# Layer-norm work moved into the first edge pass, and the two whole layer norms split in halves, in a four-layer GNN kernel

## What was changed

In the first pass, beside the edge tiles of group i, block i-1 of the sums is now copied out of `acc`, turned by one more matmul, added to x, summed over its features and centred (DVE, five small operations on at most 65 x 128), and squared with a row sum on ScalarE. x is loaded at the start of the pass instead of after the second chunk. After the pass `last_block_and_scales` does the same for block 48 and works out the degree scales and the reciprocal deviations for all nodes; the reciprocal deviation is folded into the first dense scale, and x itself is multiplied by it in the dense block, ahead of the output bias. The middle and the last layer norm become `layer_norm_by_halves`, in which ScalarE squares one half while VectorE centres the other, and the output is stored in two halves. The branch on `fast` now comes right after the first pass; its other side, not taken here, keeps the old order.

```diff
+TURN = LATE + 5
+NORMED = 13
...
+            def square(i):
+                j = i - 1
+                act.wait_ge(norm.centred, i)
+                act.activation(m.tmp[:, 4, :], x_flat[:, bass.ds(j * D, D)], ACT.Square, accum_out=m.st[1][:, bass.ds(j, 1)])
+
...
                 for v in range(GROUP):
+                    if k and v == 13:
+                        square(i)
...
                 wait(pe, added, g - 2)
+                if u == TURN and not (isinstance(i, int) and i == 0):
+                    pe.wait_ge(norm.taken, i)
+                    nc.tensor.matmul(m.ps[:, u % 3, P:P + D + 1], taken_sums, m.ident[0:D + 1, 0:D + 1], start=True, stop=True)
                 nc.tensor.matmul(m.ps[0:D + 1, u % 3, 0:P], feat[:, u, :], onehot[:, u, :], start=True,
                                  stop=True).then_inc(summed, 1)
...
+            def chain(i, u):
+                j = i - 1
+                g = i * RING0 + u
+                rows, total = x_flat[:, bass.ds(j * D, D)], m.st[0][:, bass.ds(j, 1)]
+                if u == LATE + 2:
+                    wait(dve, added, g)
+                    dve.tensor_copy(taken_sums, m.acc[0:D + 1, bass.ds(j * P, P)]).then_inc(norm.taken, 1)
+                    dve.wait_ge(norm.taken, i)
+                if u == TURN:
+                    dve.wait_ge(summed, g + 1)
+                    dve.tensor_copy(m.deg[:, bass.ds(j, 1)], m.ps[:, u % 3, P + D:P + D + 1])
+                    dve.tensor_tensor(rows, rows, m.ps[:, u % 3, P:P + D], ALU.add).then_inc(norm.placed, 1)
+                if u == TURN + 2:
+                    dve.wait_ge(norm.placed, i)
+                    dve.tensor_reduce(total, rows, axis=AX.X, op=ALU.add).then_inc(norm.totalled, 1)
+                if u == TURN + 4:
+                    dve.wait_ge(norm.totalled, i)
+                    dve.scalar_tensor_tensor(rows, total.broadcast_to([P, D]), -1.0 / D, rows, op0=ALU.mult, op1=ALU.add
+                                             ).then_inc(norm.centred, 1)
+
...
+                        if not (isinstance(i, int) and i == 0):
+                            chain(i, u)
                         add(i, u, bases[u % THIRD])
...
             iteration(0)
+            dve.wait_ge(m.loaded, m.loads + 16)
             with dve.Fori(1, last) as i:
                 iteration(i)
...
+            sp.wait_ge(bank_turned, len(banks))
+            sp.dma_start(m.x[:], x_rows).then_inc(m.loaded, 16)
             for c in range(NC):
                 sp.wait_ge(kept, GROUP * min(PER * c + PER, NB))
                 words = PER * NB * P // 4 if c + 1 < NC else NB * P // 4
                 sp.dma_start(counts[c], m.ring_words[:, c % 2, 0:words]).then_inc(stored[c % 2], 16)
-                if c == 1:
-                    sp.dma_start(m.x[:], x_rows).then_inc(m.loaded, 16)
...
         dve.wait_ge(s.united, groups0 + NC)
+        dve.tensor_tensor(m.x[:], m.x[:], per_node(m.st[2]), ALU.mult).then_inc(m.norm.step, 1)
+        dve.wait_ge(m.norm.step, NORMED + 1)
         dve.tensor_tensor(m.x[:], m.x[:], per_feature(m.bout[:]), ALU.add)
...
+def layer_norm_by_halves(nc, m, update, out_dram=None):
+
+    total, variance, rstd = m.st
+    worked, rooted, stored, stored0 = m.norm.step, m.norm.rooted, m.stored[0], m.stores[0]
+    worked0, rooted0 = NORMED + 1 + 14 * m.norm.runs, 4 + 4 * m.norm.runs
+    m.norm.runs += 1
+    m.stores[0] += 0 if out_dram is None else 48
+    halves = [slice(0, NB // 2), slice(NB // 2, NB)]
+    updated, totalled, centred, squared, varied, inverted, scaled = [1, 2], [3, 4], [5, 6], [7, 9], [8, 10], [11, 13], [12, 14]
+
+    def over(t, h):
+        n = halves[h].stop - halves[h].start
+        return t[:, halves[h]].unsqueeze(2).broadcast_to([P, n, D])
+
+    def x(h):
+        return m.x[:, halves[h], :]
+
+    with nc.Block() as block:
+        @block.vector
+        def _(dve):
+            for h in range(2):
+                if update is not None:
+                    dve.tensor_tensor(x(h), x(h), update[:, halves[h], :], ALU.add).then_inc(worked, 1)
+                else:
+                    dve.nop().then_inc(worked, 1)
+            for h in range(2):
+                dve.wait_ge(worked, worked0 + updated[h])
+                dve.tensor_reduce(total[:, halves[h]], x(h), axis=AX.X, op=ALU.add).then_inc(worked, 1)
+            for h in range(2):
+                dve.wait_ge(worked, worked0 + totalled[h])
+                dve.scalar_tensor_tensor(x(h), over(total, h), -1.0 / D, x(h), op0=ALU.mult, op1=ALU.add).then_inc(worked, 1)
+            for h in range(2):
+                dve.wait_ge(rooted, rooted0 + 1 + h)
+                dve.tensor_reduce(total[:, halves[h]], m.tmp[:, halves[h], :], axis=AX.X, op=ALU.add).then_inc(worked, 1)
+                dve.wait_ge(worked, worked0 + squared[h])
+                dve.tensor_scalar(variance[:, halves[h]], total[:, halves[h]], 1.0 / D, EPS, ALU.mult, ALU.add).then_inc(worked, 1)
+            for h in range(2):
+                dve.wait_ge(rooted, rooted0 + 3 + h)
+                dve.reciprocal(rstd[:, halves[h]], rstd[:, halves[h]]).then_inc(worked, 1)
+                dve.wait_ge(worked, worked0 + inverted[h])
+                dve.tensor_tensor(x(h), x(h), over(rstd, h), ALU.mult).then_inc(worked, 1)
+
+        @block.scalar
+        def _(act):
+            for h in range(2):
+                act.wait_ge(worked, worked0 + centred[h])
+                act.activation(m.tmp[:, halves[h], :], x(h), ACT.Square).then_inc(rooted, 1)
+            for h in range(2):
+                act.wait_ge(worked, worked0 + varied[h])
+                act.activation(rstd[:, halves[h]], variance[:, halves[h]], ACT.Sqrt).then_inc(rooted, 1)
+
+        if out_dram is not None:
+            @block.sync
+            def _(sp):
+                full, mid = N // P, NB // 2
+                by_block = out_dram[0:full * P, :].rearrange("(b p) d -> p b d", p=P)
+                sp.wait_ge(worked, worked0 + scaled[0])
+                sp.dma_start(by_block[:, 0:mid, :], m.x[:, 0:mid, :]).then_inc(stored, 16)
+                sp.wait_ge(worked, worked0 + scaled[1])
+                sp.dma_start(by_block[:, mid:full, :], m.x[:, mid:full, :]).then_inc(stored, 16)
+                sp.dma_start(out_dram[full * P:N, :], m.x[0:N - full * P, full, :]).then_inc(stored, 16)
+                sp.wait_ge(stored, stored0 + 48)
+
+def last_block_and_scales(nc, m, counts, attr):
+
+    step, turned, rooted = m.norm.step, m.norm.turned_last, m.norm.rooted
+    j = NB - 1
+    taken, rows, total = m.tmp.rearrange("p b d -> p (b d)")[0:D + 1, 0:P], m.x[:, j, :], m.st[0][:, j:j + 1]
+    plus, most, plus_root, most_root, most_unit, variance, deviation = (m.tmp[:, 8 + k, 0:NB] for k in range(7))
+    with nc.Block() as block:
+        @block.sync
+        def _(sp):
+            sp.dma_start(m.ring_words[:, 0, :], counts[0]).then_inc(m.dense.arrived[0], 16)
+            sp.dma_start(m.attr[:], attr).then_inc(m.loaded, 16)
+
+        @block.tensor
+        def _(pe):
+            pe.wait_ge(step, 1)
+            nc.tensor.matmul(m.ps[:, 0, 0:D + 1], taken, m.ident[0:D + 1, 0:D + 1], start=True, stop=True).then_inc(turned, 1)
+
+        @block.scalar
+        def _(act):
+            act.wait_ge(step, 6)
+            act.activation(plus_root, plus, ACT.Sqrt).then_inc(rooted, 1)
+            act.activation(most_root, most, ACT.Sqrt).then_inc(rooted, 1)
+            act.wait_ge(step, 7)
+            act.activation(m.tmp[:, 4, :], rows, ACT.Square, accum_out=m.st[1][:, j:j + 1]).then_inc(rooted, 1)
+            act.wait_ge(step, 8)
+            act.activation(deviation, variance, ACT.Sqrt).then_inc(rooted, 1)
+
+        @block.vector
+        def _(dve):
+            dve.tensor_copy(taken, m.acc[0:D + 1, j * P:(j + 1) * P]).then_inc(step, 1)
+            dve.wait_ge(turned, 1)
+            dve.tensor_tensor(rows, rows, m.ps[:, 0, 0:D], ALU.add).then_inc(step, 1)
+            dve.tensor_copy(m.deg[:, j:j + 1], m.ps[:, 0, D:D + 1]).then_inc(step, 1)
+            dve.wait_ge(step, 2)
+            dve.tensor_reduce(total, rows, axis=AX.X, op=ALU.add).then_inc(step, 1)
+            dve.wait_ge(step, 3)
+            dve.tensor_scalar(plus, m.deg[:], 1.0, None, ALU.add).then_inc(step, 1)
+            dve.tensor_scalar(most, m.deg[:], 1.0, None, ALU.max).then_inc(step, 1)
+            dve.wait_ge(step, 4)
+            dve.scalar_tensor_tensor(rows, total.broadcast_to([P, D]), -1.0 / D, rows, op0=ALU.mult, op1=ALU.add
+                                     ).then_inc(step, 1)
+            dve.wait_ge(rooted, 3)
+            dve.tensor_scalar(variance, m.st[1][:], 1.0 / D, EPS, ALU.mult, ALU.add).then_inc(step, 1)
+            dve.reciprocal(m.dinv1[:], plus_root).then_inc(step, 1)
+            dve.reciprocal(most_unit, most_root).then_inc(step, 1)
+            dve.wait_ge(rooted, 4)
+            dve.reciprocal(m.st[2][:], deviation).then_inc(step, 1)
+            dve.wait_ge(step, 10)
```

(46 more changed lines are left out.)

## What the kernel has to compute

```python
x = layernorm(x + rgcn(x, weight, src, dst, edge_type))      # layer 0: sum over in-edges of x[src] @ W[edge_type]
x = layernorm(x + gcn3(x, edge_index, Ws, bs, W_out, b_out)) # layer 1: three GCN layers, norm = dinv[src]*dinv[dst]
x = layernorm(x + mlp_gru(x, edge_index, edge_weight, ...))  # layer 2: MLP on every edge, sum by dst, GRU
x = layernorm(x + gcn(x, edge_index, weight, bias))          # layer 3: one GCN layer
# N = 6250 nodes, 206250 edges sorted by dst, 64 features, layernorm over the 64 features, all float32
```

## The kernel as it stood

| what | us |
|---|---|
| median of the timed runs | 4854.61 |
| the profiled execution, its own time | 4852.92 |
| its span | 4850.6 |
| busy, PE / DVE / ACT / POOL | 3645.0 / 3108.1 / 2408.0 / 3097.2 |
| stretch 90 to 2195 us (first pass, 2105 us): busy PE / DVE / ACT / POOL | 1372.23 / 1515.85 / 1318.37 / 1543.09 |
| the 98 turning matmuls of `sums_to_rows` (L1826), from 2198.80 | 21.14 |
| one pass over all of x in a layer norm: DVE L1911, L1913, L1917, L1919, L1925 / ACT square L1930 | 3.42 each / 2.82 |
| middle layer norm (`update` None) begins, DVE | 2712.22 |
| last layer norm begins, DVE | 4815.69 |

### Its profile

The page is one execution under the profiler, slowest core; times in us unless marked ns, Lnnn a source line. Parts: engine busy times, 40 slices in busy tenths (PEclk is TensorE's granted clock), DMA queues, the critical chain, the costliest instruction groups (busy, mean ns, idle before and its releaser), DMA issues. The chain is left out here.

```text
span 4850.6 us, 106159 instructions
## 1 busy us (share of the span) xinstructions
PE 3645.0 (75%) x21919; PEld 2590.0 (53%) x21919; DVE 3108.1 (64%) x7896; ACT 2408.0 (50%) x6369; POOL 3097.2 (64%) x3284
## 2 busy tenths in 40 slices
PE   5666666666666666667999688888888888888885
PEld 2333333333333333334555577777777777777774
DVE  4777777777777777774111466666666767676665
ACT  5566666666666666662110154444444544444442
POOL 4377777777777777770000177777777777777772
PEclk9755555555555555557999799999999999999997
DMA  9521222122122212225666244444444444444442
GB/s 348 195 53 26 66 53 52 28 53 53 27 53 53 53 27 53 53 53 201 273 267 251 75 126 135 120 134 119 135 121 133 122 133 122 129 123 123 134 121 71
DMA packets 419593, 541.47 MB, mean 112 GB/s; under 512 B 91772, under 2 KB 352092, under 8 KB 406540
## 3 DMA queue, kind: packets, MB, share of 16 engines
q1 hardware_dynamic: 313916, 373.10, 22.8%
q0 software_dynamic: 105168, 162.77, 14.8%
HBM read 436.74 MB, written 98.81 MB: 110 GB/s over the span
## 5 line engine op out<-in xcount | busy, mean ns | idle before, releaser
L1513 POOL DMA_INDIRECT store<-p_table,store x1612 | 1522.4, 944 | 1059.9 <-ACT store L1436 570.3
L688 POOL DMA_INDIRECT store<-rel_table,store x1612 | 1521.1, 944 | 552.4 <-issue 490.9
L712 PE MATMUL ps<-store 128*65 128x128 f32 x3224 | 1053.5, 439 | 488.6 <-DMA store<-rel_table,store 342.9
L712 PEld LDWEIGHTS ps<-store 128*65 128x65 f32 x3224 | 499.8, 213 | 855.8 <-DVE arena L762 597.6
L1672 DVE SCALAR_TENSOR_TENSOR arena<-ps,attr,store 128x128 f32<-128x128 f32 x1612 | 561.6, 349 | 394.9 <-DMA store<-p_table,store 303.3
L1568 PE MATMUL ps<-arena,ident 128*128 128x128 f32 x3224 | 687.8, 296 | 164.2 <-DVE arena L1672 150.8
L652 ACT CAST arena<-ps 128x392 fp8e4<-128x392 f32 x784 | 800.1, 1020 | 0.0
L762 DVE TENSOR_TENSOR arena<-arena,ps 65x128 f32 x1612 | 450.5, 279 | 539.4 <-PE ps L712 412.2
L650 ACT ACTIVATE arena<-ps,less 128x392 bf16<-128x392 f32 x784 | 460.6, 587 | 636.5 <-PE ps L703 585.6
L1448 ACT ACTIVATE store<-ps 128x128 f32<-128x128 f32 x1612 | 451.4, 280 | 645.6 <-PE ps L1571 597.4
L1578 PE MATMUL ps<-arena,store 128*128 128x128 f32 x3224 | 665.4, 289 | 100.5 <-DVE arena L1680 62.6
(11 more groups left out here) (218 smaller groups left out, 3267.9 us busy)
## 6 DMA issues: line engine op xcount, KB each, us to landing
arena<-counts SPq DMA_DIRECT2D x36, 3136.0 KB, 10.3
arena<-q_table SPq DMA_DIRECT2D x1612, 64.0 KB
rel_table<-arena SPq DMA_DIRECT2D x49, 1024.0 KB, 5.9
counts<-arena SPq DMA_DIRECT2D x12, 3136.0 KB
arena<-counts SPq DMA_DIRECT2D x24, 1536.0 KB
store<-rel_table,store POOLq DMA_INDIRECT x1612
store<-p_table,store POOLq DMA_INDIRECT x1612
arena<-last_counts SPq DMA_DIRECT2D x3, 784.0 KB, 4.4
```

What stands on the lines that cost most here:

```text
L688: pool.indirect_dma_start(feat[:, u, 0:D], None, table, bass.IndirectOffsetOnAxis(ap=stage[:, u:u + 1], axis=0)).then_inc(landed[u], 16)
L712: nc.tensor.matmul(m.ps[0:D + 1, u % 3, 0:P], feat[:, u, :], onehot[:, u, :], start=True, stop=True).then_inc(summed, 1)
L1513: pool.indirect_dma_start(feat[:, u, :], None, p_table, bass.IndirectOffsetOnAxis(ap=stage[:, u:u + 1], axis=0)).then_inc(landed[u], 16)
```

## Measured

Run time went down by 0.94%.

The kernel with the change took 4811.08 us (median of 4 runs, 4810.74 to 4813.19), the kernel before, measured beside it, 4855.29 us (4 runs, 4851.52 to 4866.37). The ratio is 0.9906 with a 95% interval of 0.9889 to 0.9923: 44 us, or 0.9%, faster.

A forecast was written before the change was run, and what follows sets the result against it. GpSimd's gathers were taken to set the first pass, and the first chunk of counts the first dense product. Gains of 37 (bridge), 3 (middle norm) and 5 (last norm and store) sum to 45 us, giving 4809 us, range 4799 to 4824.

The forecast's parts named there:

- the bridge between the first pass and the dense products: From the pass's last operation to the first dense product: early block work brings that product near 2211 us, 37 us earlier.
- a transfer would set the new bridge: At the first dense product: it waits for the first chunk of counts, landing about 10.3 us after issue; operations left, some 6.
- The terms of the norms and the store: Middle and last layer norm and output store, worked in halves: 3 us less for each norm, 2 us for the store.
- The multiplication of x in the dense block: In the dense block: 3.4 us of VectorE work, claimed to fall under the first chunk's products.
- the work should fit in its gaps: First pass: GpSimd sets the pace, so VectorE's added 1.3 us in each of 48 groups fits its idle time.
- The rival for a slower kernel: First pass: VectorE's and TensorE's in-order waits set the pace, adding 62 us, time 4872 us; chance of slower 0.03.

## Looking back

### Why the prediction was right, and the step that missed

The prediction was 4809 us (range 4799 to 4824) and faster, from gains of 45 us (bridge 37, norms and store 8) and nothing lost in the pass; it came out at 4811.08, 44 us under the kernel before. That it came so near is in part luck. The medians are 44 us apart, the two profiled spans only 41.1, and there errors cancel: the bridge brought 1.6 us more than the 37, and the pass, at nothing in the sum, cost 2.8, with 2.2 more in stretches that the sum did not have.

**The main cause: the bridge between the first pass and the dense products.** Before, after the last operation of the pass, TensorE turned all 49 blocks (21 us), then came the degrees and a whole layer norm in single file, and the first dense product stood 51.25 us behind the pass. With 48 of the 49 blocks turned, added and centred beside the gathers, it stands 12.66 us behind: 38.6 of the 41.1 us by which the two profiled spans differ. With the whole norms put back and only the early rows kept, the kernel still took 34 us less than before (ratio 0.9936, 0.9919 to 0.9953), and the bridge was 12.52 us; with only the two later norms and the store in halves, and all 49 blocks still turned and normed behind the pass, it took 9 us less, with a bridge of 51.28 us.

**That a transfer would set the new bridge** held. The prediction put the first product at the landing of the first chunk of counts, about 10.3 us behind its issue. It came 10.3 us behind it, and the profile names that transfer as the releaser. An extra operation of 3.42 us at the head of VectorE's chain of small operations left the product at 12.40 us behind the pass; two of them, 6.75 us, moved it to 15.50. Counted from the start, the product was put near 2211 and 37 us earlier; it came at 2213.45, 34.9 us earlier, because the pass itself ended 3.7 us later than before. From the end of the pass the gain was 38.6 us.

**The terms of the norms and the store.** The middle norm was to lose 3 us and lost 3.1, the last one 3 and lost 3.2: ScalarE's square of 2.82 us, which VectorE had waited for, now runs beside the centring of the other half. Storing by halves was put at 2 us. The stretch from the end of the last multiplication to the end went from 13.6 to 12.3 us, 1.3 less; over all eight traces (these two and those of six variants) it is 13.6 and 14.3 with the store whole and 11.6 to 12.3 with it halved (12.1 on average), so about 1.8. The store's own packets end 9.2 us behind the multiplication before and 7.1 after, which is the 2 us; they take 8.2 us either way, so the store does run at its own rate, as the prediction supposed. The Trainium skill, in "Perfetto Trace Analysis", DMA Optimizations, says that splitting a transfer may let some of it start sooner; the trace agrees, the first half leaving 2.1 us ahead of the end of the multiplication.

**The multiplication of x in the dense block** was said to fall under the first chunk's products. It did: 2217.53 to 2220.95 us, and after it and the bias VectorE waited 5.01 us for TensorE.

**The step that failed: "the work should fit in its gaps".** The prediction took the first pass to be set by GpSimd's gathers, 1.25 us each, and so to get no longer by VectorE's added work, which it put at 1.3 us in each of 48 groups. That GpSimd sets the pace is right. VectorE got 48 groups of five small operations, and the idle time of GpSimd stayed 552.4 us; with three more sums in each group VectorE was busy 12.5 us longer, and the pass grew by another 1.9 us only. The 1.3 us were too high: VectorE was busy 1548.2 us in the stretch 90 to 2195, where it had been 1515.9, so 0.7 us a group. (A group also takes 41 us by its gathers, 33 times 1.25, not the 43 that the prediction has.) But the pass did get 2.8 us longer, because one of the five operations reaches GpSimd itself. The centring reads two tensors of SBUF, the gather reads its row numbers there, and in 36 of 48 groups the centring falls on the start of a gather; those gathers took 1.016 us on average instead of 0.944, and one of them 1.11 us:

```profile
1815.17 0.94 POOL L703 DMA_INDIRECT store<-rel_table,store  x1 [0.30 <-issue]
...
1816.42 1.11 POOL L703 DMA_INDIRECT store<-rel_table,store  x1 [0.30 <-issue]
...
1816.50 0.21 DVE L799 SCALAR_TENSOR_TENSOR arena<-st,arena  x1
```

With the centring left out of the pass, and everything else of the change in it, the pass was 2014.97 us from first gather to last, against 2015.08 with nothing of the change in it and 2017.72 with all of it (three runs with the same plain gather). The Trainium skill has the rule in "SBUF — State Buffer", Who interferes with whom: a VectorE instruction with two SBUF inputs contends with a GpSimd instruction that reads SBUF, because the second input comes through a shared read interface. The trace agrees: the gathers that met the centring are the long ones, while those that met the sums (one SBUF input) took 0.94 us.

The rival for a slower kernel, 62 us on top because VectorE's and TensorE's waits set the pace of the pass, did not happen; the miss of 2.8 us came by another way than the one that was feared. The 0.9 us ahead of the first gather and the 1.0 us in the edge stage are left as they are: the edge stage took from 2085.3 to 2098.1 us in the eight traces, and no run was made for them.

### What to carry to other kernels

Work that stands alone between two stages is worth its full length on the path; beside a stage whose pace another engine sets it costs nearly nothing, so move it there block by block, and look in the trace for what the next stage will then wait for (here a load of 10.3 us, which hid 4 us of small operations). When the pace is set by GpSimd's gathers, count not only whether VectorE has idle time but which of its added operations read two tensors of SBUF. To size a term of 3 us where totals scatter by 10, read the stretch in the traces, and compare only traces whose untouched instructions have the same length.

### What the runs showed of the hardware

- **A gather is held back for a sharply bounded moment.** Over the traces of the five kernels that centre in the pass, a centring that starts 0.05 us before a gather made it 0.98 us long, at the same moment 1.03, 0.05 us after 1.09 and 0.12 us after 1.15; from 0.15 us after the start on it was 0.94 again, and so it was for one that starts 0.09 us before or earlier (a gather alone: 0.94; the centring: 0.21). Four of the 240 fall out of this order: three gathers of 0.94 to 0.97 us with the centring 0.06, 0.09 and 0.13 us after the start, and one of 1.21 us with it 0.17 us after. The lengthening is close to the time by which the centring ends later than 0.12 us after the gather's start. That fits one short read of SBUF by the gather at about 0.12 us, an explanation from these figures and not one that a run took apart.
- **A copy did not hold a gather back.** The copy of each block out of `acc` goes from SBUF to SBUF and has one input (65x128 float32, 0.23 us). In the traces with the extra 3.42 us behind the pass and with three more sums in each group, it began within 0.15 us of the start of 36 gathers, and all took 0.94 or 0.95 us.
- **So the cost of the centring depends on phase.** The same code of the pass took 2013.89 us in one trace (+2.8 to before) and 2011.58 in another (+0.5, the run with one extra operation of 3.42 us behind the pass): there 22 of the 48 centrings began 0.08 to 0.15 us before a gather, just clear of it or nearly so. Three sums ahead of the centring pushed it to about 0.12 us after the start in many groups, and the sum of all gathers rose to 4.7 us over that of the kernel before.
- **The plain gather has a length of its own in each run:** a median of 944 ns in five of the eight traces and of 947 ns in three, all three from one session, in which a fourth trace had 944 and the kernel before had a median of 4862 us instead of 4854; what sets it was not looked for. That alone is 4 us from the first gather to the last (2011.09 and 2015.08 without any centring).
